# A four-layer kernel for one core: the state-space stage with dt, one convolution row and silu of z in another place

## The chip, the cores and the metric

The kernel runs on one core of a Trainium2 chip. A core has TensorE (PE: matmuls, into PSUM), VectorE (DVE), ScalarE (ACT: activations, with a function table that has to be loaded), GpSimd (POOL) and a queue for DMAs (SP). Each engine takes its own instructions in the order written and waits on semaphores for the others. The metric is the time on the device in microseconds (us) of one launch, the median of several runs.

## The reference

Four layers follow one another, on a batch of 8 images of 64 x 64 positions and 192 channels, and each adds its result to its input: a state-space block (Mamba-2 style, called SSD here), a selective scan in four directions, and two depthwise 3x3 convolutions. Only the first block matters for this change. Cut to that part, with `xs` the normalised and convolved image as 4096 tokens:

```python
h = layernorm(xs, ln1_w, ln1_b)
zxbcdt = h @ in_proj_w.T
z = zxbcdt[..., :DIN]                                  # DIN = 384, 6 heads of 64
xBC = zxbcdt[..., DIN:DIN + CONVDIM]                   # 384 + 64 + 64 rows
dt = jax.nn.softplus(zxbcdt[..., DIN + CONVDIM:] + dt_bias)
xBC = jax.nn.silu(causal_conv1d(xBC, conv1d_w, conv1d_b))   # 4 taps along the tokens
xm, Bm, Cm = split(xBC)
y = ssd(xm, dt, -jnp.exp(A_log), Bm, Cm, CHUNK) + xm * D_skip
y = y.reshape(B, L, DIN) * jax.nn.silu(z)
y = y * jax.lax.rsqrt(jnp.mean(y * y, -1, keepdims=True) + 1e-05) * rms_w
x2 = short + y @ out_proj_w.T
```

## The kernel before

A loop over the 8 images holds all the layers, stage after stage. The SSD stage (`ssd`) cuts the 4096 tokens of an image into `NT` = 8 blocks of `T` = 512 tokens, and each block into `NQ` = 4 quarters q of 128. It is a software pipeline of `NT + 3` = 11 steps. In step s five things are interleaved:

- **norm** of block s: mean (`pe_mean`, L466), centring (`dve_centre`, L479), squares, variance (`pe_var`, L472), Ln and Exp for the reciprocal root (`act_rstd`, L498 and L501), `dve_scale` (L487), `act_out` (L507).
- **front** of block s-1: four projections for z and dt (`zdt`, matmul L853, copy out L800), four rows of xBC (`xbc` 0, 3, 1, 2: matmul L869, copy L817, first tap L821), the other three taps of rows 3, 1 and 2 on DVE (`conv`, L906, each followed by a small copy L908), those of row 0 on POOL (`front_gpsimd`, six dependent operations L917 and L920), dt (`dt_in` L885, four small ACT operations, `dt` L890 to L896 on DVE, which ends with `da_done`), the cumulated sums (`sums`, L876), their Exp (`decays`, L824) and silu of z and xBC (`silu`, L829 to L839).
- **back** of block s-2, by quarters: transposes (`tok`, L959, copy L929), products with dt (`xdt`, L1000 and L1007), the decay matrix (`seg`, L971 to L983; Exp `e`, L932; its operand comes from POOL, `decays`, L1072), `score` (L1011 to L1028), `y` (matmul L989; DVE L1033, L1036 and the gate with z L1038), `square` and `rms` (L936 to L944); POOL multiplies by D (`skip`, L1077).
- **tail** of block s-3: transposes `yt` (L1050, copy L1043), the output projection `out` (L1056) and its addition to the image (L1064).

Six steps of an image (s = 3 to 8) have front, back and tail all at once. The order on each engine is written out by hand: one list of calls for ACT, PE, DVE and POOL. PE begins the back of a step with `tok` 0, which waits for all of `silu` of the step before (`silu_out`). It begins `seg` 0 only when both additions of `tail("out")` are done (`out_added`), since they share PSUM banks. Row 3 of xBC goes into the bank of row 0, so its matmul waits until ACT has copied row 0 out. PE issues `sums` after the last `y`, and it waits for `da_done`. `rms` and `decays` use Ln and Exp; `silu` needs the other table, so a step has two table loads: one is asked for by name behind `tok` 0 (L1133), the other stands ahead of the first Silu (L829).

Of the kernel before, what the change touches and what calls it, by code (L numbers as in the profile page):

```python
# [18 lines left out]
D2 = 2 * C  # L19
# [681 lines left out]
def ssd(m, xs, weights, taps):  # L701

    nc = m.nc
# [66 lines left out]
    def by_head(v):  # L770
# [5 lines left out]
    nth = {j: n for n, j in enumerate(ORDER)}  # L776
    by_dve = [j for j in ORDER if j]
    names = ("zdt_mm", "zdt_in", "xbc_mm", "xbc_in", "conv_first", "conv_tap", "conv_pool", "kept_pool", "kept_dve", "dt_in", "dt_step",
             "dt_done", "da_done", "sums_mm", "decays", "silu_out", "tok_mm", "tok_out", "xdt_done", "xdl_done", "r_done",
             "seg_mm", "e_done", "cb_mm", "cbm_done", "scored_done", "y_mm", "y_read", "inter_mm", "state_mm", "state_done",  # L780
             "state_decayed", "y_inter", "y_skipped", "y_gated", "squared", "rms_log", "rms_rstd", "y_normed", "yt_mm", "yt_out", "out_mm", "out_added",
             "skipped") + LayerNorm.NAMES
# [10 lines left out]
    def front_scalar(act, at, b, step, q=None):  # L793
        xbc, zdt = xbc_of[b % 2], zdt_of[b % 2]
        if step == "zdt":
            n = NQ * b + q
            act.wait_ge(at["zdt_mm"], n + 1)
            if b >= 2 and q == 0:
                act.wait_ge(at["y_gated"], NQ * (b - 1))
            nc.scalar.copy(zdt[:, q, :], m.ps[:, bank(b + 1, ZDT[q]), 0:DIN0]).then_inc(at["zdt_in"], 1)  # L800
        elif step == "dt":
            act.wait_ge(at["dt_in"], b + 1)
            nc.scalar.activation(dte, dtr, ACT.Abs).then_inc(at["dt_step"], 1)
            act.wait_ge(at["dt_step"], 4 * b + 1)
            nc.scalar.activation(dte, dte, ACT.Exp, scale=-1.0).then_inc(at["dt_step"], 1)
            act.wait_ge(at["dt_step"], 4 * b + 2)
            nc.scalar.activation(dtw, dte, ACT.Identity, bias=1.0).then_inc(at["dt_step"], 1)
            act.wait_ge(at["dt_step"], 4 * b + 3)
            nc.scalar.activation(dtl, dtw, ACT.Ln).then_inc(at["dt_step"], 1)
        elif step == "xbc":  # L810
            n = NP * b + nth[q]
            act.wait_ge(at["xbc_mm"], n + 1)
            if b and q == 0:
                act.wait_ge(at["kept_pool"], b)
            elif b:
                act.wait_ge(at["kept_dve"], len(by_dve) * (b - 1) + by_dve.index(q) + 1)
            nc.scalar.copy(xb[:, q, 3:], m.ps[:, bank(b + 1, XBC[nth[q]]), :]).then_inc(at["xbc_in"], 1)  # L817
            act.wait_ge(at["xbc_in"], n + 1)
            if b >= 2 and nth[q] == 0:
                act.wait_ge(at["inter_mm"], NQ * (b - 1))  # L820
            nc.scalar.activation(xbc[:, q, :], xb[:, q, 0:T], ACT.Copy, scale=cw[:, q, 0:1]).then_inc(at["conv_first"], 1)  # L821
        elif step == "decays":
            act.wait_ge(at["sums_mm"], b + 1)
            nc.scalar.activation(dec_of[b % 2], m.ps[:, bank(b + 1, SUMS), 0:3 * NQ * HEADS].rearrange("p (a q h) -> p a q h", a=3, q=NQ),  # L824
                                 ACT.Exp).then_inc(at["decays"], 1)
        elif step == "silu":
            act.wait_ge(at["zdt_in"], NQ * (b + 1))
            act.wait_ge(at["dt_in"], b + 1)
            nc.scalar.activation(zdt[:, :, 0:D2], zdt[:, :, 0:D2], ACT.Silu)  # L829
            for j in ORDER:  # L830
                if j == 0:
                    act.wait_ge(at["conv_pool"], 6 * (b + 1))
                else:
                    act.wait_ge(at["conv_tap"], 3 * (len(by_dve) * b + by_dve.index(j) + 1))
                if j < BC:
                    ins = nc.scalar.activation(xbc[:, j, :], xbc[:, j, :], ACT.Silu, bias=cb[:, j:j + 1])
                else:
                    nc.scalar.activation(xbc[0:DS, BC, :], xbc[0:DS, BC, :], ACT.Silu, bias=cb[0:DS, BC:BC + 1])
                    ins = nc.scalar.activation(xbc[0:DS, BC + 1, :], xbc[DS:128, BC, :], ACT.Silu, bias=cb[DS:128, BC:BC + 1])  # L839
            ins.then_inc(at["silu_out"], 1)  # L840
# [152 lines left out]
    def back_vector(dve, at, b, step, q=None):  # L993
# [15 lines left out]
        elif step == "score":  # L1009
            dve.wait_ge(at["cb_mm"], n + 1)  # L1010
            nc.vector.tensor_tensor(cbm[:, q % 2, :], m.ps[:, 0, 0:Q], upto, ALU.mult).then_inc(at["cbm_done"], 1)  # L1011
            dve.wait_ge(at["cbm_done"], n + 1)
            dve.wait_ge(at["e_done"], n + 1)
            e3 = e[:, q % 2, :].rearrange("p (h i) -> p h i", h=HEADS)
            nc.vector.tensor_tensor(e3, e3, cbm[:, q % 2, :].rearrange("p (o i) -> p o i", o=1).broadcast_to([128, HEADS, Q]),
                                    ALU.mult).then_inc(at["scored_done"], 1)

            dve.wait_ge(at["inter_mm"], n + 1)
            if n:
                dve.wait_ge(at["state_done"], n)  # L1020
            nc.vector.tensor_tensor(by_head(state), by_head(state), heads(dec[0:DS, 2, q, :]), ALU.mult).then_inc(at["state_decayed"], 1)
            if q == 0 and b:
                dve.wait_ge(at["yt_mm"], N2 * b)
            nc.vector.tensor_tensor(by_head(y[:, q, :]), by_head(m.ps[:, INTER, 0:D2]), heads(dec[:, 0, q, :]),
                                    ALU.mult).then_inc(at["y_inter"], 1)
            dve.wait_ge(at["state_mm"], n + 1)
            dve.wait_ge(at["state_decayed"], n + 1)
            nc.vector.tensor_tensor(state, state, m.ps[0:DS, 1, 0:D2], ALU.add).then_inc(at["state_done"], 1)  # L1028
        elif step == "y":
            yq = y[:, q, :]  # L1030
            dve.wait_ge(at["y_mm"], n + 1)
            dve.wait_ge(at["y_inter"], n + 1)
            nc.vector.tensor_tensor(yq, yq, m.ps[:, 4, 0:D2], ALU.add).then_inc(at["y_read"], 1)  # L1033
            dve.wait_ge(at["y_read"], n + 1)
            dve.wait_ge(at["skipped"], n + 1)
            nc.vector.tensor_tensor(yq, yq, xtok[:, q, 0:D2], ALU.add).then_inc(at["y_skipped"], 1)  # L1036
            dve.wait_ge(at["y_skipped"], n + 1)
            nc.vector.tensor_tensor(yq, yq, zdt[:, q, 0:D2], ALU.mult).then_inc(at["y_gated"], 1)  # L1038

    def tail_scalar(act, at, b, step):  # L1040
# [74 lines left out]
    def at_step(s, eng, at, *five):  # L1115

        def bound(b, do):
            def one(*step):
                if 0 <= b < NT:
                    do(eng, at, b, *step)  # L1120
            return one
        return [bound(s - 3 + i, do) for i, do in enumerate(five)]

    with Stage(nc, *names) as sems, nc.Block() as block:
        at = dict(zip(names, sems))

        @block.scalar
        def _(act):
            for s in range(NT + 3):
                tail, back, front, norm = at_step(s, act, at, tail_scalar, back_scalar, front_scalar, norm_scalar)  # L1130
                norm("square")
                back("tok", 0)
                nc.scalar.preload_act_table_set(LN_EXP)  # L1133
                front("zdt", 0)
                back("tok", 1)
                front("zdt", 1)
                tail("yt")
                front("zdt", 2)
                back("tok", 2)
                front("zdt", 3)  # L1140
                back("tok", 3)
                norm("rstd")
                front("xbc", 0)
                back("e", 0)
                back("e", 1)
                front("xbc", 3)
                back("e", 2)
                back("e", 3)
                back("square", 0)
                front("xbc", 1)  # L1150
                back("square", 1)
                front("xbc", 2)
                front("dt")
                back("square", 2)
                norm("norm")
                back("square", 3)
                back("rms")
                front("decays")
                front("silu")

        @block.tensor
        def _(pe):
            norm_tensor(pe, at, 0, "mean")
            for s in range(NT + 3):
# [9 lines left out]
                back("tok", 3)  # L1174
                front("xbc", 0)
                norm("var")
                tail("out")
                front("xbc", 3)
                back("seg", 0)
                front("xbc", 1)  # L1180
                back("seg", 1)
# [11 lines left out]
        def _(dve):  # L1193
            for s in range(NT + 3):
# [4 lines left out]
                back("xdt", 2)  # L1199
                back("xdt", 3)  # L1200
                norm("scale")
                tail("out")
                back("score", 0)
                back("score", 1)
                back("y", 0)
                back("score", 2)
                back("y", 1)
                back("score", 3)
                front("dt_in")
                back("y", 2)  # L1210
                back("y", 3)
                front("dt")
                front("conv", 3)
                front("conv", 1)
                front("conv", 2)

# [1152 lines left out]
```

## Time and profile before

| | |
|---|---|
| time, median of 3 runs | 27994.83 us (27981.98 to 28007.52) |
| time of the profiled execution | 27990.44 us |
| its span, first to last instruction | 27988.9 us |
| busy PE / DVE / ACT / POOL | 89% / 85% / 75% / 76% of the span |
| mean granted clock of TensorE | 0.947 |
| SSD stage of the first image | about from 95 to 556 us |

The profile is one execution. In a row of the timeline the first number is the start in us from the beginning of the span, the second the time until the last instruction of the group ended, then engine, line and operation; `x3` means three instructions merged, and a bracket at the end is idle time of the engine ahead of it with what ended it. Two instructions of one engine can overlap by a tenth of a us, as a pipeline does. POOL's spans are rough. A step in the steady part of the stage runs for instance from the `tok` matmuls at 299.34 us to those at 350.29 us.

### The profile page before, as it was taken

What the parts mean: (1) busy time and instruction counts of PE and PEld (TensorE: products, weight loads), DVE (VectorE), ACT (ScalarE), POOL (GpSimd) and SP (SyncE); (2) the same over time, 40 slices, a digit from 0 to 9 for tenths busy, and PEclk for the clock granted to TensorE, in tenths of its full rate; (3) what the DMA queues carried; (4) which work ended last, traced back from release to release, by engine and by line L of the source; (5) the groups of instructions that cost most, each with busy time, mean ns of one, the idle gap of its engine ahead of it and who ended that gap; (6) DMA issues with size and microseconds to landing.
All of it is one profiled execution on the core that took longest, in us unless ns stands there. A gap on an engine that the chain in (4) does not pass through costs nothing. (4 is left out here: it accounts for less than half of the span.)

```text
span 27988.9 us, 298606 instructions
## 1 busy us (share of the span) xinstructions
PE 24871.7 (89%) x83552; PEld 12176.8 (44%) x83552; DVE 23791.4 (85%) x23376; ACT 21025.9 (75%) x39400; POOL 21307.0 (76%) x9542
## 2 busy tenths in 40 slices
PE   8899888998889988899888998889988899888998
PEld 3444334443344433444334443344433444334443
DVE  6799867998679986799867998679986799867998
ACT  4799647996479964799647996479964799647996
POOL 3799737997379973799737997379973799737997
PEclk8999989999899998999989999899998999989999
DMA  0121101211011110111101221011110111101111
GB/s 8 48 61 61 44 8 48 61 61 44 8 48 61 61 44 8 48 61 61 44 8 48 61 61 44 8 48 61 61 44 8 48 61 61 44 8 48 61 61 44
DMA packets 796830, 1243.08 MB, mean 44 GB/s; under 512 B 220800, under 2 KB 238080, under 8 KB 792064
## 3 DMA queue, kind: packets, MB, share of 16 engines
q1 hardware_dynamic: 795136, 1223.32, 14.6%
q8 instruction: 718, 11.76, 0.2%
q14 instruction: 976, 8.00, 0.1%
HBM read 1155.89 MB, written 67.11 MB: 44 GB/s over the span
## 5 line engine op out<-in xcount | busy, mean ns | idle before, releaser
L1593 PE MATMUL ps<-arena,ident 128*128 128x512 f32 x24576 | 11621.7, 597 | 80.4 <-POOL arena L1978 80.4
L1408 DVE TENSOR_TENSOR_SCAN arena<-arena,ps 128x512 f32<-128x512 f32 x6912 | 8322.0, 1253 | 2.0 <-issue 2.0
L1408 DVE TENSOR_TENSOR_SCAN arena<-ps,arena 128x512 f32<-128x512 f32 x5376 | 6493.6, 1256 | 97.7 <-ACT ps L1790 97.7
L1968 POOL TENSOR_TENSOR arena<-arena 128x1536 f32<-128x1536 f32 x1792 | 6181.4, 3457 | 36.2 <-DVE arena L1408 35.1
L1593 PEld LDWEIGHTS ps<-arena,ident 128*128 128x128 f32 x24576 | 4350.9, 190 | 4267.9 <-issue 3788.1
L1978 POOL TENSOR_TENSOR arena<-arena 128x1536 f32<-128x1536 f32 x1728 | 5977.8, 3463 | 205.0 <-ACT arena L1810 203.5
L1801 ACT ACTIVATE scaled<-arena,cols 128x384 f32<-128x384 f32 x9216 | 5245.7, 607 | 963.9 <-PE ps L1561 931.8
L1790 ACT ACTIVATE arena<-arena 128x512 f32<-128x512 f32 x6912 | 4779.8, 715 | 14.4 <-PE ps L1593 13.3
L1561 PE MATMUL ps<-ident,scaled 128*128 128x128 f32 x27648 | 4009.3, 277 | 764.4 <-DVE arena L1408 631.0
L1561 PEld LDWEIGHTS ps<-ident,scaled 128*128 128x128 f32 x27648 | 3169.4, 141 | 3258.3 <-DVE arena L1408 1736.1
L1790 ACT ACTIVATE ps<-arena 128x512 f32<-128x512 f32 x5376 | 3570.7, 679 | 334.9 <-DVE arena L1408 300.1
L1420 DVE TENSOR_TENSOR arena<-arena,ps 128x1536 f32<-128x1536 f32 x1792 | 3091.8, 1725 | 11.3 <-PE ps L1572 11.3
L1978 POOL TENSOR_TENSOR arena<-arena,spare 128x1536 f32<-128x1536 f32 x576 | 1994.4, 3463 | 44.5 <-ACT arena L1810 44.2
L416 DVE SCALAR_TENSOR_TENSOR ps<-arena,ps 96x1008 f32<-96x1008 f32 (+9 forms) x1984 | 1887.6, 1031 | 149.8 <-PE ps L362 149.8
L362 PE MATMUL ps<-arena 96*96 96x504 f32 (+4 forms) x3936 | 1746.3, 607 | 178.7 <-PEq L176 162.0
L460 POOL TENSOR_TENSOR arena<-arena 96x512 f32<-96x512 f32 (+1 forms) x256 | 323.8, 1265 | 1530.5 <-ACT arena L493 1521.3
L1995 POOL TENSOR_TENSOR sp_e<-arena,sp_e 128x512 f32<-128x512 f32 x768 | 979.1, 1275 | 436.3 <-ACT arena L1757 368.5
L345 POOL TENSOR_TENSOR arena<-arena 96x1024 f32<-96x1024 f32 (+1 forms) x352 | 826.9, 2354 | 544.7 <-ACT arena L385 544.7
L1072 POOL TENSOR_TENSOR arena<-arena 128x768 f32<-128x768 f32 x256 | 418.7, 1637 | 1058.9 <-DVE arena L896 933.6
L362 PEld LDWEIGHTS ps<-arena 96*96 96x96 f32 (+1 forms) x3936 | 687.3, 176 | 1219.6 <-issue 1215.4
L385 ACT ACTIVATE arena<-ps,arena 96x1024 f32<-96x1024 f32 (+1 forms) x352 | 389.8, 1107 | 1065.1 <-DVE ps L416 1063.0
L487 DVE TENSOR_TENSOR arena<-arena 96x512 f32<-96x512 f32 (+1 forms) x448 | 285.4, 683 | 986.9 <-ACT arena L501 986.9
(187 smaller groups left out, 32508.5 us busy)
## 6 DMA issues: line engine op xcount, KB each, us to landing
arena<-rows SPq DMA_DIRECT2D x3520, 256.0 KB, 3.3
spare<-rows SPq DMA_DIRECT2D x576, 256.0 KB, 3.3
arena<-x SPq DMA_DIRECT2D x16, 1536.0 KB, 13.1
x<-arena SPq DMA_DIRECT2D x16, 1536.0 KB, 10.7
arena<-x SPq DMA_DIRECT2D x64, 384.0 KB, 8.4
out<-arena SPq DMA_DIRECT2D x64, 384.0 KB, 3.0
rows<-xd SPq DMA_DIRECT2D x256, 64.0 KB, 2.8
arena<-L_conv_fc_w SPq DMA_DIRECT2D x16, 576.0 KB, 5.3
```

The costliest lines, as they stand in the source:

```text
L345: nc.gpsimd.tensor_tensor(rows(dst, t, r), rows(dst, t, r), side[:, i % AHEAD, 0, :], ALU.add).then_inc(side_added, 1)
L362: ins = nc.tensor.matmul(acc[:, ya - r0:yb - r0, xa:xb], diag[:, t * len(PE_TAPS) + j, :], src4[:, t, sa:sb_, ca:cb], start=(j == 0), stop ...
L416: ins = nc.vector.scalar_tensor_tensor(o, x, wcol, o, ALU.mult, ALU.add)
L1408: nc.vector.tensor_tensor_scan(flip(states(b, n, t)), flip(decays), flip(adds), carry[:, k, N2 * n + t:N2 * n + t + 1], ALU.mult, ALU.add) ...
L1420: nc.vector.tensor_tensor(out, out, each, ALU.mult).then_inc(at["hc_ready"], 1)
L1561: ins = nc.tensor.transpose(bank(b, n, t)[:, j * 128:(j + 1) * 128], scaled[:, j, t * 128:(t + 1) * 128], m.ident[:, :])
L1593: nc.tensor.matmul(m.ps[:, t, :], m.ident[:, :], states(b, n, t), start=False, stop=(n == SUMS[t][-1])).then_inc(at[Y_MM[t]], 1)
L1790: nc.scalar.activation(out, delta[:, b % 2, t, :], ACT.Exp, scale=aneg[:, b // NT, t, n:n + 1]).then_inc(at["da_ready"], 1)
L1801: nc.scalar.activation(scaled[:, j, :], turned[:, j, :], ACT.Copy, scale=b_cols[:, b % 2, j, n:n + 1]).then_inc(at["scaled_out"], 1)
L1968: nc.gpsimd.tensor_tensor(three(dbu[:, no % DB, :]), du[:, b % 2, :, :], each, ALU.mult).then_inc(at["db_ready"], 1)
L1978: nc.gpsimd.tensor_tensor(out, out, each, ALU.mult).then_inc(at["hp_ready"], 1)
L1995: ins = nc.gpsimd.tensor_tensor(sp_e, sp_l, sp_e, ALU.subtract)
```

## The change

Nothing is computed in another way; calls are moved in the lists of ACT, PE and DVE, and POOL's list stays. Silu of z gets a step of its own, `gate`, for block s-2, so one step later, with a semaphore `gate_out` that the gating operation on DVE waits for. ACT asks for the Ln/Exp table behind `tok` 3 and no longer behind `tok` 0, copies row 0 of xBC out ahead of `rstd`, row 3 ahead of the four `e`, does dt's four small operations ahead of the squares and `decays` ahead of the last square. PE does the matmul of row 3 ahead of `out`. DVE does the taps of row 3 (`conv` 3) ahead of `tail("out")`, `dt_in` ahead of the first y, and `dt` ahead of the third y (`y` 2).

```diff
-        elif step == "silu":
+        elif step == "gate":
             act.wait_ge(at["zdt_in"], NQ * (b + 1))
             act.wait_ge(at["dt_in"], b + 1)
-            nc.scalar.activation(zdt[:, :, 0:D2], zdt[:, :, 0:D2], ACT.Silu)
+            nc.scalar.activation(zdt[:, :, 0:D2], zdt[:, :, 0:D2], ACT.Silu).then_inc(at["gate_out"], 1)
+        elif step == "silu":
             for j in ORDER:
...
             dve.wait_ge(at["y_skipped"], n + 1)
+            dve.wait_ge(at["gate_out"], b + 1)
             nc.vector.tensor_tensor(yq, yq, zdt[:, q, 0:D2], ALU.mult).then_inc(at["y_gated"], 1)
...
         def _(act):
...
+                gate = at_step(s, act, at, None, front_scalar)[1]
                 norm("square")
                 back("tok", 0)
-                nc.scalar.preload_act_table_set(LN_EXP)
                 front("zdt", 0)
                 back("tok", 1)
                 front("zdt", 1)
                 tail("yt")
+                gate("gate")
                 front("zdt", 2)
                 back("tok", 2)
                 front("zdt", 3)
                 back("tok", 3)
+                nc.scalar.preload_act_table_set(LN_EXP)
+                front("xbc", 0)
                 norm("rstd")
-                front("xbc", 0)
+                front("xbc", 3)
                 back("e", 0)
                 back("e", 1)
-                front("xbc", 3)
                 back("e", 2)
                 back("e", 3)
+                front("dt")
                 back("square", 0)
                 front("xbc", 1)
                 back("square", 1)
                 front("xbc", 2)
-                front("dt")
                 back("square", 2)
                 norm("norm")
+                front("decays")
                 back("square", 3)
                 back("rms")
-                front("decays")
                 front("silu")
...
         def _(pe):
...
                 front("xbc", 0)
                 norm("var")
+                front("xbc", 3)
                 tail("out")
-                front("xbc", 3)
                 back("seg", 0)
...
         def _(dve):
...
                 norm("scale")
+                front("conv", 3)
                 tail("out")
                 back("score", 0)
                 back("score", 1)
+                front("dt_in")
                 back("y", 0)
                 back("score", 2)
                 back("y", 1)
                 back("score", 3)
-                front("dt_in")
+                front("dt")
                 back("y", 2)
                 back("y", 3)
-                front("dt")
-                front("conv", 3)
                 front("conv", 1)
                 front("conv", 2)
```

## Rows read from the trace of the kernel before

**Rows 1.** Busy time and granted clock (PEclk) in stretches: a step, then three stretches of the same matmuls.

```profile
350.29:401.24 50.95, 45.63 (x170) 25.16 (x170) 40.37 (x64) 29.91 (x57) 22.17 (x17) 0.93 0.00 1
138.46:149.75 11.29, 11.29 (x28) 6.28 (x28) 6.70 (x7) 5.69 (x10) 7.17 (x6) 0.56 0.00 0
192.73:203.56 10.83, 10.83 (x24) 5.93 (x25) 6.17 (x7) 6.59 (x12) 6.48 (x6) 0.53 0.00 0
299.34:306.10 6.76, 6.76 (x28) 4.06 (x28) 5.22 (x5) 6.72 (x13) 5.20 (x4) 1.00 0.00 0
```

**Rows 2.** Timeline of PE: one row of step 2, the others of a steady step.

```profile
138.46 2.32 PE L959 MATMUL ps<-ident,arena 128*128 128x128 f32 x8 [4.19 <-ACT arena L836]
...
299.34 1.43 PE L959 MATMUL ps<-ident,arena 128*128 128x128 f32 x8 [2.23 <-ACT arena L836]
...
306.10 1.98 PE L869 MATMUL ps<-arena 96*128 96x512 f32 x4
...
308.78 5.31 PE L1056 MATMUL ps<-arena 128*96 128x512 f32 x12
...
315.65 1.46 PE L971 MATMUL ps<-arena 128*128 128x384 f32 x4
...
341.44 1.47 PE L876 MATMUL ps<-arena 128*128 128x24 f32 x6 [2.59 <-DVE arena L896]
```

**Rows 3.** Timeline of ACT: one row of step 1, the others of the steady step.

```profile
137.68 0.72 ACT L836 ACTIVATE arena<-arena 128x512 f32<-128x512 f32 x1 [1.31 <-DVE arena L906]
...
300.76 1.28 ACT L1133 ACT_TABLE_LOAD   x1
...
304.67 0.55 ACT L800 COPY arena<-ps 128x390 f32<-128x390 f32 x1
...
308.98 0.69 ACT L498 ACTIVATE arena<-ps,eps 96x512 f32<-96x512 f32 x1 [2.24 <-PE ps L472]
...
310.23 0.56 ACT L817 COPY arena<-ps 128x512 f32<-128x512 f32 x1
...
343.93 0.21 ACT L824 ACTIVATE arena<-ps 128x72 f32<-128x72 f32 x1
...
345.44 1.49 ACT L829 ACTIVATE arena<-arena 128x1536 f32<-128x1536 f32 x1
```

**Rows 4.** Timeline of DVE in the steady step.

```profile
310.36 1.29 DVE L487 TENSOR_TENSOR arena<-arena 96x512 f32<-96x512 f32 x2 [0.22 <-ACT arena L501]
...
314.13 0.68 DVE L1064 TENSOR_TENSOR arena<-arena,ps 96x512 f32<-96x512 f32 x1 [1.89 <-PE ps L1056]
...
340.55 0.18 DVE L890 SCALAR_TENSOR_TENSOR arena<-arena 128x24 f32<-128x24 f32 x1
...
341.30 3.41 DVE L906 SCALAR_TENSOR_TENSOR arena<-arena 128x512 f32<-128x512 f32 x3
...
347.01 2.33 DVE L906 SCALAR_TENSOR_TENSOR arena<-arena 128x512 f32<-128x512 f32 x3
```

**Rows 5.** Timeline of POOL: the first two operations of row 0's convolution, and the decays.

```profile
311.63 1.04 POOL L917 TENSOR_TENSOR arena<-arena 128x512 f32<-128x512 f32 x1 [2.49 <-ACT arena L821]
312.75 1.27 POOL L920 TENSOR_TENSOR arena<-arena 128x512 f32<-128x512 f32 x1
...
341.46 1.91 POOL L1072 TENSOR_TENSOR arena<-arena 128x768 f32<-128x768 f32 x1 [16.17 <-DVE arena L896]
```

**Rows 6.** Timeline of DVE where it overlaps POOL, in step 2 and in the steady step.

```profile
160.49 1.58 DVE L1015 TENSOR_TENSOR arena<-arena 128x768 f32<-128x768 f32 x1 [0.20 <-ACT arena L932]
161.99 1.62 DVE L1021 TENSOR_TENSOR arena<-arena 64x384 f32<-64x384 f32 x1
...
303.81 2.95 DVE L1007 TENSOR_TENSOR arena<-arena 128x384 f32<-128x384 f32 x1
```

**Rows 7.** Timeline of POOL at the same two places.

```profile
161.33 1.86 POOL L920 TENSOR_TENSOR arena<-arena 128x512 f32<-128x512 f32 x1
...
304.88 1.47 POOL L1072 TENSOR_TENSOR arena<-arena 128x768 f32<-128x768 f32 x1
```

More of the change, by code:

```diff
@@ L778, in ssd @@
     names = ("zdt_mm", "zdt_in", "xbc_mm", "xbc_in", "conv_first", "conv_tap", "conv_pool", "kept_pool", "kept_dve", "dt_in", "dt_step",
-             "dt_done", "da_done", "sums_mm", "decays", "silu_out", "tok_mm", "tok_out", "xdt_done", "xdl_done", "r_done",
+             "dt_done", "da_done", "sums_mm", "decays", "silu_out", "gate_out", "tok_mm", "tok_out", "xdt_done", "xdl_done", "r_done",
              "seg_mm", "e_done", "cb_mm", "cbm_done", "scored_done", "y_mm", "y_read", "inter_mm", "state_mm", "state_done",
```

## The prediction

> **What bounds the kernel now.** I read three views in this order: busy time and granted clock by stretch, then the timeline of each engine over one steady step of the SSD stage, then the places where DVE and POOL overlap. By the first, a steady step takes 50.95 us and PE is busy for 45.6 of them, DVE 40.4, ACT 29.9, POOL 22.2 [rows 1]. No engine is full, so the step is a loop of waits, and the reader should look for where PE stands still. PE does so at two places. It waits 2.59 us for `da_done` ahead of `sums`, and 2.23 us ahead of `tok` 0 for ACT's last silu [rows 2]. From `tok` 0 at 299.34 to the last y it has work all the time; `seg` 0 starts at 315.65 [rows 2]. So the loop has two halves. In the first, from `tok` 0 to `seg` 0, PE's own work is the limit. In the second, `seg` 0 to the next `tok` 0, it is PE up to the last y, then DVE's gate and ACT's chain of square, rms, decays, table load and silus. Whatever delays `seg` 0 delays the whole step.
>
> **The second half, `seg` 0 to `tok` 0.** Silu of z leaves ACT's chain: 1.49 us, less 0.1 of overlap with the next, 1.4. `decays` leaves it too, 0.21 [rows 3]. Together 1.6 gained. Against it, `dt` on DVE (340.55 to 341.30, so 0.75 [rows 4]) now stands ahead of y 2, whose first operation frees the bank that PE's y 3 waits for: 0.75 on the path. `dt_in` and ACT's four small operations fall into idle time of DVE and ACT, nothing; if that is gone they cost some tenths. There is a second effect. POOL's first `decays` waits for `da_done`; it ran at 341.46, beside the taps of row 3 [rows 5], and those three took 3.41 us where the same three took 2.33 without it [rows 4]. So this POOL operation costs DVE 1.08. With `da_done` early it runs beside y 2, which has two operations that read both inputs from SBUF as the taps do, on the path to ACT's third square. Bounds: 0 (they miss each other) to 1.08; I take 1.08, since POOL started 0.08 after `dt` ended and y 2 follows at once. Half-sum: -1.6 + 0.75 + 1.08 = +0.2 (at best -0.85). The chain on DVE behind y 3 gets shorter by `dt` and three taps, but in a steady step it ends at 349.34 [rows 4], just before ACT comes to its last silu (345.44 + 1.4, then four of about 0.7 [rows 3]), so that alone gives nothing. The PE wait ahead of `sums` goes, but PE waits again ahead of `yt`, for ACT.
>
> **The first half, `tok` 0 to `seg` 0, by PE's order.** The table load (1.28) leaves the head of ACT's list and silu of z (1.4) comes in, so the third z copy, at 304.67 before, comes 0.1 to 1.4 later [rows 3]. I take 0.8: done at 306.0, in time for the matmul of row 0 at 306.10 [rows 2]; at the far end PE waits 0.5. ACT was through with `tok` 3 at 308.98 - 2.24 = 306.74 [rows 3]; now 307.2. The table load then lies in what was a wait, and the copy of row 0 starts at 308.5, not 310.23. PE wants row 3 into the same bank behind `var`, at 308.78, and gets it at 308.5 + 0.56 = 309.1: 0.3 lost. Row 3 takes 1.8, `out` 5.31, so `out` ends at 316.2. Row 3's matmul used to cover the last addition (0.68 [rows 4]) and no longer does: `seg` 0 at 316.95, which is 1.3 later than 315.65. This is the floor.
>
> **The row in the middle of the step.** DVE must now do `scale` (two operations, 1.29 [rows 4]) and three taps (2.33) ahead of the two additions. Left alone they would be done in time. But POOL starts row 0's convolution 1.40 after ACT's copy of row 0 (310.23 to 311.63 [rows 3, 5]), now at 308.5 + 1.4 = 309.9, and a pair of its operations takes 2.5, three pairs 7.4 [rows 5]. `scale` cannot begin before Ln, now behind the copy, plus 1.38 (308.98 to 310.36 [rows 3, 4]): about 311.1. So all five fall into POOL's stretch. What happens then is seen in step 2 [rows 6, 7]: a DVE operation started at 160.49 and ended at 162.07; POOL's L920, started at 161.33, took 1.86 and not the usual 1.27 [rows 5]; the next DVE operation started at 161.99 and ended at 163.61, 0.42 after POOL's at 163.19. They take turns, one for one. In turns from POOL's second operation (ends 312.3), with 0.55 for a `scale`, 0.6 for a tap, and 0.95 and 1.15 for POOL's two kinds after a wait: `scale` 312.85, POOL 313.8, `scale` 314.35, POOL 315.5, tap 316.1, POOL 317.05, tap 317.65, POOL 318.8, tap 319.4. Then the small copy, 0.15, and both additions, 1.3: `seg` 0 at 320.85, which is 5.2 later. The ceiling is that DVE gets in only when POOL is through (309.9 + 7.4 = 317.3), does its 3.6 us and the additions: 322.4, 6.7 later. I take 5.2, between 1.3 and 6.7, since step 2 is the nearest row.
>
> The Trainium skill (SBUF — State Buffer, Who interferes with whom) says that a DVE instruction with two SBUF inputs and a GpSimd instruction that reads SBUF block each other for a whole instruction, the one that starts second waiting. By that rule each of the five waits for one POOL operation, 5.2. One row goes further: L1007, started at 303.81, took 2.95 and ended at 306.76, behind a POOL operation that itself began only at 304.88 and ended at 306.35 [rows 6, 7], so it was passed over; by that row the sum goes towards 6.7.
>
> **Clock.** The granted clock falls after PE has stood still. Behind a wait of 4.19 us [rows 2] the 28 matmuls from 138.46 took 11.29 us at a mean of 0.56 (mostly the level of 1.2 GHz), those from 299.34 took 6.76 at 1.00 (2.4 GHz), behind a wait of 2.23 [rows 1, 2]: 4.5 us. Now PE stands 320.85 - 316.2 = 4.6 us ahead of `seg` 0. Bounds 0 to 4.5 a step; I take 2.5, as part of a low stretch may pass while PE waits. I count it for four of the six full steps, since step 3 had a low stretch already (0.53 [rows 1]) and the stage's last full step is open: 10 us an image.
>
> **Step 1** has no back or tail. There ACT's last silu waited 1.31 for the taps [rows 3]; that wait and the 1.6 go: -2.9 us an image.
>
> **Sum.** Six full steps of 5.2 + 0.2: 32.4; clock 10; step 1 -2.9; 39.5 us an image, 8 images, 316 us. The profiled execution took 27990.4 and its span was 27988.9; 4 us lie between it and the median of the runs. 27994.8 + 316 is 28310.
>
> **Rivals.**
> - The convolution row costs DVE nothing (POOL and DVE don't meet, or the turns go to DVE). `seg` 0 is then 1.3 late and the second half gains 0.85: 6 x 0.45 - 2.9, about 0, so 27995, no change. For it: the five operations have 5 us of room up to 316.2. Against it: rows 6 and 7. Chance 0.15.
> - Faster: the shorter PE waits keep the clock at its upper level. If the row costs nothing and three low stretches an image (those of rows 1 in steps 2 and 3, and one more as an estimate) go, 3 x 4.5 + 0.2 = 13.7 an image: 110 us, 27885. It decides if the last tap ends before 316.2, when `out` does; each us behind that costs 48 us in all. For it: the wait ahead of `sums` goes. Against it: the new wait ahead of `yt`. Chance 0.10.
> - Slower still: DVE is passed over as L1007 was, and each low stretch costs the full 4.5: 6 x 6.9 + 18 - 2.9 = 56.5 an image, 452 us, 28447. Chance 0.15.
>
> **How the numbers follow.** The forecast has 0.60. Its own range runs from two thirds of the turns and no clock loss (6 x 3.7 - 2.9 = 19.3 an image, 28150) to the turns with the full clock loss (6 x 5.4 + 18 - 2.9 = 47.5, 28375). For 8 in 10 the range takes in the slower case and the one without change: 27960 to 28470; the faster one and the far tail stay out. A measurement of this kernel tells about 0.2%, 56 us, from no change. Slower 0.60 + 0.15 = 0.75, same 0.15, faster 0.10.
>
> **What would show it.** In the profile after: taps of row 3 (L906) of about 1.5 to 1.9 us each beside L917 and L920, and `scale` likewise; the second addition (L1064) ending near 320.8 - 299.3 = 21.5 us after `tok` 0, and PE waiting about 4.6 us there for DVE; a step of 56 us or more, not 51; the y 2 group on DVE beside POOL's L1072; silu of z no longer ahead of the silus of xBC, and no PE wait at `sums`. The prediction is wrong if taps beside POOL take 0.8 us, or if `seg` 0 keeps its distance of 16.3 us from `tok` 0.

## The result and the profile after

| | before | after |
|---|---|---|
| median of 4 runs, us | 27997.4 (27982.0 to 28007.5) | 28424.5 (28421.5 to 28429.3) |
| ratio, 95% interval | | 1.0153 [1.0137, 1.0169] |
| granted clock over the span | 0.947 | 0.938 |

The change costs 427 us, 53.4 an image. Forecast was 316, 39.5 an image. The page of after begins so (busy time, share of the span, instructions), and further down it has the group of L487, the line in the layer norm's helper that `scale` and the other norms run:

```profile
span 28421.8 us, 298862 instructions
PE 25102.4 (88%) x83552; PEld 12251.4 (43%) x83552; DVE 24058.5 (85%) x23376; ACT 21012.0 (74%) x39400; POOL 21346.6 (75%) x9542
...
L487 DVE TENSOR_TENSOR arena<-arena 96x512 f32<-96x512 f32 (+1 forms) x448 | 344.2, 814 | 1005.1 <-ACT arena L501 1005.1
```

PE, DVE, ACT and POOL have as many working instructions as before; what changed is how long they take and how long engines stand still. The mean of L487 is 814 ns, where it was 683. In the first image, read from PE's timeline (`tok` 0, `seg` 0, y 0, next `tok` 0), a step divides like this. From here on, the first half of a step is the stretch from `tok` 0 to `seg` 0, the `seg` section that from `seg` 0 to y 0, and the second half that from y 0 to the next `tok` 0.

| step | before: first half, `seg` section, second half: whole, us | after |
|---|---|---|
| 2 | 19.14, 10.60, 24.53: 54.27 | 13.89, 19.91, 27.23: 61.03 |
| 3 | 21.01, 10.12, 24.53: 55.66 | 21.36, 14.38, 24.78: 60.52 |
| 4 to 7 | 16.3, 10.12, 24.5: 50.95 | 21.3 to 21.5, 14.2 to 16.4, 24.3 to 24.8: 60.5 to 62.2 |
| 8 | 20.12, 10.12, 24.53: 54.77 | 20.42, 11.62, 23.92: 55.96 |

The other images look alike, but the sections at a lower clock vary: the `seg` sections of steps 3 to 8 take 60.7 in every image of before, and in after 88 to 89 in six images and 95 in two.

The steady step in stretches, by windows of after (columns as in [rows 1]): `tok` 0 to `seg` 0, `seg` 0 to y 0, y 0 to the next `tok` 0.

```profile
318.90:340.23 21.33, 16.68 (x51) 7.70 (x51) 18.39 (x16) 12.26 (x21) 16.70 (x13) 0.97 0.00 0
340.23:356.39 16.16, 16.16 (x29) 6.46 (x29) 6.27 (x9) 1.62 (x2) 4.45 (x3) 0.62 0.01 2
356.39:380.69 24.30, 20.37 (x94) 13.49 (x92) 19.99 (x39) 15.83 (x34) 1.47 (x1) 0.79 0.00 0
```

In the middle stretch PE is busy for every one of its 16.16 us, yet the same matmuls took 10.12 before. The granted clock of the stretch is 0.62 of 2.4 GHz, so most of it ran at the lower level, 1.2 GHz. PE's timeline of that step shows what came just before:

```profile
318.90 1.40 PE L960 MATMUL ps<-ident,arena 128*128 128x128 f32 x8
...
328.86 1.96 PE L870 MATMUL ps<-arena 96*128 96x512 f32 x4 [0.39 <-ACT arena L817]
330.65 5.32 PE L1058 MATMUL ps<-arena 128*96 128x512 f32 x12
...
340.23 2.90 PE L972 MATMUL ps<-arena 128*128 128x384 f32 x4 [4.26 <-DVE arena L1066]
...
368.53 1.79 PE L990 MATMUL ps<-arena 128*128 128x64 f32 x12 [1.33 <-DVE arena L1034]
370.12 1.42 PE L877 MATMUL ps<-arena 128*128 128x24 f32 x6
```

PE stands still for 4.26 us ahead of `seg` 0, for the second addition, where it had gone straight on [rows 2]. `seg` 0 then takes 2.90, not 1.46. The wait ahead of `sums` is gone. Why the addition is late is on DVE's and POOL's timelines, to be read side by side:

```profile
330.74 2.34 DVE L487 TENSOR_TENSOR arena<-arena 96x512 f32<-96x512 f32 x2 [1.07 <-ACT arena L501]
333.01 4.64 DVE L907 SCALAR_TENSOR_TENSOR arena<-arena 128x512 f32<-128x512 f32 x3
337.57 1.22 DVE L909 COPY arena<-arena 128x3 f32<-128x3 f32 x1
338.71 1.27 DVE L1066 TENSOR_TENSOR arena<-arena,ps 96x512 f32<-96x512 f32 x2
```

```profile
330.67 1.27 POOL L921 TENSOR_TENSOR arena<-arena 128x512 f32<-128x512 f32 x1
332.01 1.97 POOL L918 TENSOR_TENSOR arena<-arena 128x512 f32<-128x512 f32 x1
334.06 1.59 POOL L921 TENSOR_TENSOR arena<-arena 128x512 f32<-128x512 f32 x1
335.73 1.37 POOL L918 TENSOR_TENSOR arena<-arena 128x512 f32<-128x512 f32 x1
337.18 1.59 POOL L921 TENSOR_TENSOR arena<-arena 128x512 f32<-128x512 f32 x1
338.71 0.18 POOL L922 COPY arena<-arena 128x3 f32<-128x3 f32 x1
```

`scale` takes 2.34 and not 1.29, the three taps 4.64 and not 2.33, and POOL's operations from the second row on 1.37 to 1.97, where they took 1.04 and 1.27 [rows 4, 5]. Of the two `scale` operations only the first waited: the trace has 1.74 and 0.68 for them, and 1.52, 1.64 and 1.41 for the taps. The small copy ends at 338.79, just after POOL's last large operation. Step 2 has no `out` and no addition, but it has the row in its middle as well, there ahead of `score` 0 (DVE), and PE waits inside the `seg` section:

```profile
151.40 4.64 DVE L907 SCALAR_TENSOR_TENSOR arena<-arena 128x512 f32<-128x512 f32 x3
155.97 1.22 DVE L909 COPY arena<-arena 128x3 f32<-128x3 f32 x1
157.11 0.28 DVE L1012 TENSOR_TENSOR arena<-ps,arena 128x128 f32<-128x128 f32 x1
```

```profile
157.44 0.48 PE L979 MATMUL ps<-arena 64*128 64x128 f32 x2 [1.89 <-DVE arena L1012]
162.36 1.62 PE L983 MATMUL ps<-arena 64*128 64x384 f32 x2 [4.43 <-DVE arena L1029]
```

### The profile page after: what moved, and what is told of

It is laid out like the page before. It is cut to its first block and busy times, and to the rows that moved or that the text cites. A ratio compares the mean times of both kernels' runs of the same rounds, so it can differ in the third digit from the quotient of the medians.

```text
span 28421.8 us, 298862 instructions
## 1 busy us (share of the span) xinstructions
PE 25102.4 (88%) x83552; PEld 12251.4 (43%) x83552; DVE 24058.5 (85%) x23376; ACT 21012.0 (74%) x39400; POOL 21346.6 (75%) x9542
## 5 line engine op out<-in xcount | busy, mean ns | idle before, releaser
L933 ACT ACTIVATE arena<-ps 128x768 f32<-128x768 f32 x256 | 208.0, 812 | 1696.3 <-PE ps L972 1696.3
L487 DVE TENSOR_TENSOR arena<-arena 96x512 f32<-96x512 f32 (+1 forms) x448 | 344.2, 814 | 1005.1 <-ACT arena L501 1005.1
```

## The experiments

All kernels were timed against before (27997 to 28001 us beside them); ratios are to before, with 95% intervals. "After" and "before" name the kernel from which each is made; diffs show the lines that matter, with "..." for what is left out.

| kernel | median, us | ratio |
|---|---|---|
| e1_conv3_last | 27935.3 | 0.9977 [0.9968, 0.9987] |
| e2_small_pool | 27936.4 | 0.9979 [0.9969, 0.9988] |
| e3_row3_alone | 28473.9 | 1.0170 [1.0153, 1.0187] |
| e4_filled_wait | 28248.7 | 1.0090 [1.0073, 1.0107] |
| e5_row3_before | 27875.8 | 0.9956 [0.9940, 0.9973] |
| e6_gate_alone | 27973.7 | 0.9992 [0.9983, 1.0002] |
| e7_dt_alone | 28032.3 | 1.0012 [1.0002, 1.0021] |
| e9_decays_held | 27874.1 | 0.9956 [0.9940, 0.9973] |
| e8_dt_behind_y2 | 27876.0 | 0.9955 [0.9942, 0.9969] |
| e10_both | 27817.5 | 0.9935 [0.9922, 0.9949] |

**1. After, with DVE's convolution row put behind the last y again.**

```diff
                 norm("scale")
-                front("conv", 3)
                 tail("out")
...
                 back("y", 3)
+                front("conv", 3)
                 front("conv", 1)
```

> The changed kernel with one call moved back: DVE does the taps of row 3 behind the last y again. Theory A (in the middle of the step DVE's two scale operations and three taps take turns with POOL's convolution of row 0, seg 0 comes late, and TensorE's clock falls in the wait): seg 0 about 17.6 us after tok 0 instead of 21.4, the taps 2.3 us for three, seg 0 to y 0 in 10.1 us instead of 14 to 16, a step of 51 to 52 us and a time of 27970 to 28040. Theory B (the loss comes from the orders on PE and ACT: row 3's matmul ahead of out, the table load ahead of row 0, dt ahead of y 2): the step stays near 60 us and the time above 28300.

489 us of after's time go with this one line, and without it the kernel is 62 us faster than before, where 27970 to 28040 was expected. A step takes 52.2 to 53.1 us: 18.05 to `seg` 0 and 10.19 from there to y 0. PE's wait shrinks to 0.98, and the `seg` matmuls run at their old pace:

```profile
303.39 5.32 PE L1058 MATMUL ps<-arena 128*96 128x512 f32 x12
309.69 1.53 PE L972 MATMUL ps<-arena 128*128 128x384 f32 x4 [0.98 <-DVE arena L1066]
```

`scale` still meets POOL in this kernel, and is longer for it than in after, 3.19 us in every full step. That costs nothing here: the second addition then waits for `out`. DVE's rows:

```profile
303.48 3.19 DVE L487 TENSOR_TENSOR arena<-arena 96x512 f32<-96x512 f32 x2 [1.52 <-ACT arena L501]
...
308.75 0.68 DVE L1066 TENSOR_TENSOR arena<-arena,ps 96x512 f32<-96x512 f32 x1 [1.48 <-PE ps L1058]
```

So it is the taps and their copy, on top of `scale`, that push the addition past the end of `out`.

**2. After, with POOL's six operations of row 0 cut to 32 of their 512 columns.** The row stays in the middle of DVE's step.

```diff
-            nc.gpsimd.tensor_tensor(product, xb[:, 0, k:k + T], cw[:, 0, k:k + 1].broadcast_to([128, T]),
+            nc.gpsimd.tensor_tensor(product[:, 0:32], xb[:, 0, k:k + 32], cw[:, 0, k:k + 1].broadcast_to([128, 32]),
...
-            nc.gpsimd.tensor_tensor(xbc[:, 0, :], xbc[:, 0, :], product, ALU.add).then_inc(at["conv_pool"], 1)
+            nc.gpsimd.tensor_tensor(xbc[:, 0, 0:32], xbc[:, 0, 0:32], product[:, 0:32], ALU.add).then_inc(at["conv_pool"], 1)
```

> The changed kernel with POOL's six operations of row 0's convolution on 32 of 512 columns (so 480 columns of row 0 lack three of their four taps); everything else as in the changed kernel. Theory A: the row in the middle costs DVE nothing without POOL beside it: three taps in 2.3 us, seg 0 about 17.6 us after tok 0, no low clock behind it, a step of 51 to 52 us, a time of 27950 to 28040. Theory B: above 28300, since no order is touched.

The same time as the first, from the other side: the row can stay where it is if POOL is out of the way. DVE's timeline has the taps and the copy back at their durations of before, and the addition comes in time:

```profile
304.84 2.33 DVE L907 SCALAR_TENSOR_TENSOR arena<-arena 128x512 f32<-128x512 f32 x3
307.08 0.16 DVE L909 COPY arena<-arena 128x3 f32<-128x3 f32 x1
...
308.62 0.68 DVE L1066 TENSOR_TENSOR arena<-arena,ps 96x512 f32<-96x512 f32 x1 [0.79 <-PE ps L1058]
```

So it is not the five operations that cost, but that they meet POOL's six.

**3. Before, with row 3's path alone moved** (on ACT `xbc` 0 ahead of `rstd` and `xbc` 3 ahead of `e`, on PE `xbc` 3 ahead of `out`, on DVE `conv` 3 ahead of `out`). The diff has DVE's part.

```diff
                 norm("scale")
+                front("conv", 3)
                 tail("out")
...
                 front("dt")
-                front("conv", 3)
                 front("conv", 1)
```

> The kernel before with the path of row 3 alone moved: ACT copies row 0 ahead of rstd and row 3 behind it, PE does row 3 ahead of out, DVE its taps ahead of tail out; dt, decays, silu of z and the table loads as before. Theory A: the whole loss is here, seg 0 about 21 us after tok 0, then low clock, a step of 57 to 62 us, a time of 28300 to 28480. Theory B (dt ahead of y 2 and the table load carry it): within 0.3% of before, 27950 to 28080.

More than the whole change costs: +477. `seg` 0 comes 21.08 after `tok` 0 (in steps 7 and 8 of the first image 27.25 and 24.74, at a granted clock of 0.72 and 0.79), and the `seg` section takes 18.56 in step 2, 14.3 to 15.7 in steps 3 to 7 and 11.65 in step 8. The other edits then gave 49 us back. DVE's rows repeat those of after to 0.02 us:

```profile
334.87 2.36 DVE L487 TENSOR_TENSOR arena<-arena 96x512 f32<-96x512 f32 x2
337.15 4.64 DVE L906 SCALAR_TENSOR_TENSOR arena<-arena 128x512 f32<-128x512 f32 x3
341.72 1.22 DVE L908 COPY arena<-arena 128x3 f32<-128x3 f32 x1
```

**4. After, with PE given something to do in its wait:** four matmuls behind `out`, into a bank that `seg` 0 overwrites.

```diff
                 tail("out")
+                tail("fill")
                 back("seg", 0)
```

> The changed kernel with four more matmuls of 96x512 behind out, into a PSUM bank that seg 0 overwrites and that nobody reads: 3.4 us of work in PE's wait of 4.3 us. Theory A, with the clock as a part of its own (it falls because PE stands still): seg 0 as late as in the changed kernel (21 to 22 us after tok 0), but seg 0 to y 0 in 10 to 11 us instead of 14 to 16, a step of 56 to 57 us, a time of about 28210 (27 us an image less). If the slow stretch behind seg 0 has another cause (DVE or ACT late behind the row): seg 0 to y 0 stays at 14 to 16 us and the time at 28400 or above.

`seg` 0 is as late as in after (21.4 to 21.7), but from there to y 0 every full step takes 10.19 or 10.20. By windows of this kernel, the same stretches as the first two of after's above:

```profile
312.01:333.39 21.38, 20.14 (x58) 9.04 (x59) 18.41 (x16) 12.30 (x21) 16.72 (x13) 1.00 0.00 1
333.39:343.58 10.19, 10.19 (x28) 4.37 (x29) 6.41 (x9) 1.62 (x2) 4.45 (x3) 1.00 0.00 1
```

The clock is 1.00 here, against 0.62. So of after's 427 us, 176 go when the wait is filled. Summed over the eight images, the `seg` sections of the six full steps alone lose 235 us in after. The difference is in part the price of the filler: it also stands behind the last `out` of an image, where no wait covers it, and step 9's first half is longer with it.

```profile
578.40 6.48 PE L1059 MATMUL ps<-arena 128*96 128x512 f32 x12
584.72 3.60 PE L1064 MATMUL ps<-arena 128*96 128x512 f32 x8
588.61 7.86 PE L362 MATMUL ps<-arena 96*96 96x512 f32 x18 [0.30 <-PEq L1130]
```

These are PE's last `out` of the first image, the filler (L1064, two records to a matmul) and the next stage. Outside the stage, counted from the last `out` of an image, this kernel is 31 us slower than after, and step 9's first halves are 15 us longer.

**5. After, with row 3's whole path as before**; what is left is the new place of `dt` (with `dt_in` and `decays`) and of silu of z (with the table load). **6 and 7. Each of these two on its own.**

```diff
 # e5, from after: ACT
-                front("xbc", 0)
                 norm("rstd")
-                front("xbc", 3)
+                front("xbc", 0)
                 back("e", 0)
                 back("e", 1)
+                front("xbc", 3)
 # and on PE xbc 3 behind out, on DVE conv 3 behind y 3
```

> The changed kernel with the whole path of row 3 as before (ACT: rstd, row 0, two e, row 3; PE: out, then row 3; DVE: taps behind the last y); silu of z in the next step, the later table load, early dt and decays stay. Theory A (row 3's place is the whole loss, of which 1.7 us a step is the order on PE and ACT and shows in e1 as seg 0 at 18.05 and not 16.3 us after tok 0): seg 0 at 16.3 to 16.6, seg 0 to the next tok 0 in 34.5 to 35.0 as in e1, a step of 51 us, a time of 27830 to 27890. Rival: the early row 3 on PE and ACT is worth something by itself, then not below the 27935 of e1.

> The kernel before with silu of z in the next step and the table load behind tok 3; dt, decays, row 3 as before. Theory A: ACT loses 1.4 us from its chain, but the last silu then waits for row 2's taps on DVE, which end just ahead of it, so a steady step gains at most 0.2 us: time 27960 to 28010. Rival: ACT's chain alone sets the end of a step: 1.4 us for 7 steps of 8 images, 80 us, 27910 to 27925.

> The kernel before with dt_in, dt and decays in their new places and nothing else. Theory A: dt delays y 2 by 0.75 us and POOL's first decays, now beside y 2, costs up to 1.08 more, against 0.2 for decays: the step grows by 1.0 to 1.6 us, a time of 28040 to 28090. Rival: PE's wait ahead of sums (2.6 us) was worth something: the step gets shorter, a time below 27960.

Together the two moves gain 121 us; alone, the gate gains 23 (its interval reaches 1.0002, so no gain is shown) and `dt` loses 35, a little less than expected. By the parts of a step: with the gate alone the second half takes 24.37 (before 24.53), with `dt` alone 25.67, with both 24.78. None of that is a gain of 121. The larger part of the gain lies in the first halves. Before has two long ones in steps 3 to 8 of the first image, 21.01 and 20.12, in which PE is busy throughout at a granted clock of 0.76 and 0.75, by windows of before:

```profile
192.73:213.74 21.01, 21.01 (x51) 10.22 (x51) 10.21 (x13) 10.12 (x18) 11.31 (x10) 0.76 0.00 1
452.20:472.32 20.12, 20.12 (x48) 9.86 (x49) 6.74 (x10) 7.94 (x14) 9.97 (x9) 0.75 0.00 0
```

The gate alone still has two (21.06 at 0.76, 24.32 at 0.65), `dt` alone two (21.17 at 0.76, 23.68 at 0.64) and a third of 17.98 at 0.91, and with both none is over 16.62. Over the eight images the first halves of steps 3 to 8 add up to 851 us in before, 877 with the gate alone, 892 with `dt` alone and 775 with both. Why the long ones go only when both parts are there is not settled.

In the fifth kernel POOL's first `decays` (332.95 to 334.43) meets y 2, as the prediction said, and delays its second operation by 0.9 (that of y 3 takes 0.56):

```profile
332.79 0.55 DVE L1034 TENSOR_TENSOR arena<-arena,ps 128x384 f32<-128x384 f32 x1
333.37 1.47 DVE L1037 TENSOR_TENSOR arena<-arena 128x384 f32<-128x384 f32 x1
```

**8. The fifth, with POOL's first `decays` held until the last gated y; 9. the fifth, with `dt` behind y 2; 10. both.**

```diff
 # decays held, on POOL
+            if q == 0 and b:
+                pool.wait_ge(at["y_gated"], NQ * b)
 # dt behind y 2, on DVE
-                front("dt")
                 back("y", 2)
+                front("dt")
                 back("y", 3)
```

> As e5, and POOL's first decays waits for the last gated y of the block before, so that it can't run beside y 2 and y 3 on DVE. Theory A: y 2's second operation takes 0.56 us and not 1.47, the gate comes 0.9 us sooner, so does the step: 40 us less than e5, and three taps of row 3 take 3.4 us beside it. Rival: the wait of y 2 is covered by ACT's norm: the time of e5.

> As e5, with dt on DVE behind y 2, where DVE waits for PE's y 3 anyway. Theory A: PE's y 3 starts 0.75 us sooner and DVE does dt in that wait; POOL's first decays then runs beside y 3 and costs there what it cost beside y 2 (0.9 us): y 0 to the next tok 0 in 24.2 to 24.6 us instead of 24.8, 10 to 30 us less than e5, 27845 to 27865. Rival: dt ahead of y 2 was covered (ACT's norm): the time of e5, 27876.

> As e5, with dt behind y 2 and POOL's first decays held until the last gated y. Theory A: both costs in the second half go, and the last silu then waits for DVE's taps instead: y 0 to tok 0 in 23.6 to 24.2 us, 25 to 55 us less than e5, 27820 to 27850. Rival: a shorter wait at one place is given back at the next one (taps, or low clock), as in e9: 27860 to 27880.

For each alone no change can be shown against the fifth; together they gain 58 us more, and this kernel beats before by 0.65%. The second half takes 24.78 in the fifth, 24.21 in most steps with the decays held, 24.57 with `dt` behind y 2, and 23.77 with both. Over the eight images the second halves of steps 3 to 8 get 14 us shorter with the decays held, 15 with `dt` behind y 2 and 47 with both; the first halves get 8, 7 and 3 longer.

With the decays held alone, PE still waits 1.33 for y 2's bank, and ACT's last silu now waits for the taps, beside which the decays run instead. In step 5 of the first image, where the second half takes 25.48, y 3 runs at the lower clock (0.50 from 327.53 to 331.53); in steps 4, 6 and 7 it takes 1.52. PE's rows of the held kernel, steps 5 and 6:

```profile
327.53 2.79 PE L990 MATMUL ps<-arena 128*128 128x64 f32 x12 [1.33 <-DVE arena L1034]
...
379.56 1.52 PE L990 MATMUL ps<-arena 128*128 128x64 f32 x12 [1.33 <-DVE arena L1034]
```

With `dt` behind y 2 alone, the decays meet y 3 instead of y 2, by DVE's timeline of that kernel:

```profile
329.40 0.55 DVE L1034 TENSOR_TENSOR arena<-arena,ps 128x384 f32<-128x384 f32 x1
329.98 1.47 DVE L1037 TENSOR_TENSOR arena<-arena 128x384 f32<-128x384 f32 x1
```

With both, PE waits 0.74 and y 3 takes 1.52 at a clock of 1.00, and `dt` runs while DVE would wait for y 3. The decays run beside the taps, 3.41 for three. PE's and then DVE's rows of the last kernel:

```profile
325.33 1.52 PE L990 MATMUL ps<-arena 128*128 128x64 f32 x12 [0.74 <-DVE arena L1034]
```

```profile
327.04 0.55 DVE L1034 TENSOR_TENSOR arena<-arena,ps 128x384 f32<-128x384 f32 x1
327.62 0.56 DVE L1037 TENSOR_TENSOR arena<-arena 128x384 f32<-128x384 f32 x1
328.22 0.56 DVE L1040 TENSOR_TENSOR arena<-arena 128x384 f32<-128x384 f32 x1
328.69 3.41 DVE L907 SCALAR_TENSOR_TENSOR arena<-arena 128x512 f32<-128x512 f32 x3
```

## Why the prediction was right or wrong

The direction and the mechanism held: POOL and DVE take turns in the middle of the step, `seg` 0 is late by that, PE waits for it, and the clock falls behind the wait. The forecast was three quarters of the measured loss, and the experiments part it into terms as the prediction did (each difference is between two kernels of the table):

| term | forecast, us | measured, us | from |
|---|---|---|---|
| new places of `dt` and silu of z, step 1 included | 8 x (6 x 0.2 - 2.9) = -14 | -121 | fifth less before |
| row 3 ahead of `out` (the floor) | 8 x 6 x 1.3 = 62 | 60 | first less fifth |
| turns of DVE and POOL | 8 x 6 x 3.9 = 187 | 313 | fourth less first |
| clock behind the new wait | 8 x 10 = 80 | 176 | after less fourth |
| sum | 315 | 428 | |

Where in the stage each difference lies, by the traces, in us summed over the eight images of the profiled executions (step 1 counts from an image's first projection on PE; "elsewhere" is what lies between an image's last `out` and the next image's first projection, and differences under 10 say little there; entries are rounded):

| | step 1 | step 2 | first halves, 3 to 8 | `seg` sections, 3 to 8 | second halves, 3 to 8 | step 9 to last `out` | elsewhere | sum |
|---|---|---|---|---|---|---|---|---|
| fifth less before | -28 | 3 | -76 | 0 | 13 | -15 | -7 | -109 |
| first less fifth | -10 | -19 | 93 | 4 | -18 | 2 | 3 | 55 |
| fourth less first | 15 | 87 | 157 | 0 | 7 | 18 | 30 | 313 |
| after less fourth | 0 | 0 | -6 | 235 | -8 | -15 | -31 | 175 |
| after less before | -23 | 70 | 168 | 238 | -6 | -10 | -5 | 433 |

**Right.** `seg` 0 stands at 21.33 after `tok` 0 in the steady step (forecast 21.5), so 5.0 later than before (5.2), with PE's wait at 4.26 (4.6). The first and second experiments show this cause from both sides. The second half of the step changed by -0.2 to +0.25 in steps 3 to 7, on average by nothing (forecast +0.2), with POOL's decays beside y 2 as said, by DVE's timeline of after:

```profile
368.42 1.47 DVE L1037 TENSOR_TENSOR arena<-arena 128x384 f32<-128x384 f32 x1
```

Step 1 gained 23 us over the eight images, 2.9 an image (forecast 2.9). The rule of the Trainium skill (SBUF — State Buffer, Who interferes with whom) and the row of turns gave the same 5.2, and the trace of after agrees for the first `scale` and the three taps, but not for the second `scale`, which took 0.68; L1007 as a pattern for all five does not hold. The same section of the Trainium skill also counts a copy among the operations that can take the ports shared with GpSimd, when its operands meet certain conditions; the prediction had it at 0.15, and the trace shows 1.22 for it beside POOL and 0.16 without. The turns came out no longer for it because `scale` and the taps lost less than reckoned: 2.34 and 4.64, where the turns worked out had 3.25 (311.1 to 314.35) and 5.05 (to 319.4).

**Right by luck: the split of the 5.2.** The floor moved `seg` 0 by 1.7 and not 1.3 (18.05 in the first experiment, 16.31 before), and the turns by 3.3 and not 3.9. The 60 us of the floor meet the forecast only because 93 us in the first halves are set off by gains in the second halves and in steps 1 and 2 that the prediction did not have.

**Mis-sized: the clock.** "I take 2.5, as part of a low stretch may pass while PE waits", counted for four of six steps. In steps 4 to 7 of the first image the `seg` section lost 4.1 to 6.3, in step 3 4.3, in step 8 1.5: 28.5 in that image, not 10, and 238 us over the eight, not 80. The upper bound of 4.5 a step was itself too low: it was the loss of one stretch whose matmuls take 6.76 at 1.00 [rows 1], and the `seg` section takes 10.12 and ran at a mean of 0.62 for the whole of it. In the fourth kernel, where this loss is gone, only 176 us are left of the gain: about 30 go to the filler behind the last `out` of the eight images, 15 to step 9. The clock behind the new wait is therefore nearer to 235 than to 176 by this estimate, and the turns come to less than 313 by about as much.

**Mis-sized: where the turns count.** They were counted in the six full steps alone, and step 2 was not in the sum. In the full steps the first halves lose 157 (forecast 187), but step 2 loses 87, where the row delays `score` 0 and PE then waits 1.89 and 4.43. That step's loss is in part clock too: its `seg` section takes 19.91 with the filler matmuls as without, since step 2 has no `out` and so no filler, and behind the waits the granted clock is low (0.52 from 157.44 to 175.00 in after).

**Missed: the low stretches of before, -121 and not -14.** The forecast gave the shorter waits ahead of `tok` 0 and `sums` no effect on the clock; the faster rival had it. In the fifth kernel the long first halves of steps 3 and 8 go (21.01 to 16.62, 20.12 to 15.46): the first halves of steps 3 to 8 lose 76 us over the eight images. Step 1 (-28, forecast -23) and the second halves (13, forecast 10) came as forecast, and the rest lies in step 9 and outside the stage. That the shorter waits are what keeps the clock up is not shown, since either move alone leaves the long first halves in. After hid this gain, since its own `seg` 0 is late in every step: in steps 3 and 8 it comes only 0.3 to 0.4 later than before, not 5.2. So errors partly cancel, and the sum was nearer than its terms. The rival "slower still" had the better size (28447 for 28425) for one right reason, full clock loss, and one wrong one: DVE was not passed over.

## What to carry to other kernels

Before an operation with two SBUF inputs is moved on DVE, look up what GpSimd does at the new place and when: here three taps and a copy, which alone would have had room to spare, cost 489 us, the clock included, because they met six operations of POOL. A new wait of PE cost twice here, once as the wait and once as the slower clock of the work behind it, and both have to be in such a sum, for every step in which the new place comes, the ramp-up steps too. Two small changes of which neither can be told from nothing may still add up: here they gained 58 us together. That ACT's and DVE's chains end almost together, so that one hides what the other gains, fits this but is argued, not shown.

## What the runs showed of the hardware

- A copy of 128x3 elements took 1.22 us beside POOL and 0.16 alone.
- The second `scale` of after took 0.68, as in before, though a POOL operation had begun 0.39 ahead of it; that one took 1.97 and not 1.04. So the turns are not always one for one.
- Behind PE's wait of 4.26 us, the next 16.16 us had a granted clock of 0.62; with that wait filled with matmuls the same work took 10.19 us at 1.00.
- Stretches at the lower clock (0.64 to 0.76 over a first half) lengthen it by 4 to 8 us in some steps, and kernels that differ only in order have them in other steps or, as the last one in steps 3 to 8 (no step over 50.5 us in the first image), not at all.
